# First tile of tokens gathered and weighted within the routed stage; its base, the weights and the first routed rows fetched ahead

## The chip, the cores and the metric

The kernel runs on one core of one Trainium2 chip. Its five engines have their own instruction streams and meet only through semaphores: TensorE (PE), VectorE (DVE), ScalarE (ACT), GpSimd (POOL) and SyncE (SP), of which SP and POOL here mainly start DMA transfers. The metric is device time in microseconds (us) of one execution, less being better.

## The reference

Two layers follow one another on x of shape (2, 2048, 512). The first is a mixture of experts with one shared expert and 8 routed ones, two chosen per token; the second is a gated recurrent unit (GRU) over 2048 steps.

```python
# layer 0, x1 = x + this
shared_out = einsum('nh,dh->nd', silu(x @ sw1.T) * (x @ sw3.T), sw2)
s = sigmoid(x @ router_w.T + t_bias); _, topk_idx = top_k(s + router_bias, 2)
gates = s_sel / (sum(s_sel) + EPS)
H = gelu(einsum('nd,ehd->enh', x, rw1)); O = einsum('enh,edh->end', H, rw2)
routed_out = einsum('end,ne->nd', O, combine)          # two rows of O per token, each times its gate
out = (shared_out + routed_out) / 3
# layer 1, result = x1 + this
xz, xr, xh = x1 @ W_z, x1 @ W_r, x1 @ W                # the "input shares"; vz, vr, vh = cond @ C + b
z, r = sigmoid(xz_t + h @ U_z + vz), sigmoid(xr_t + h @ U_r + vr)
h = (1 - z) * h + z * tanh(xh_t + r * h @ U + vh)
```

## The kernel before

The program is a row of blocks. In each block every engine runs its own list, and no engine enters the next block before all have left this one. Products in float32 accuracy are made of three products of a high and a low part, so each tile is "split" by ACT (high part) and DVE (the rest).

1. `opening` turns x and scores it for the router; `shared_expert` computes the shared expert, sorts the rows of x by expert into the HBM tensor `x_sorted` (9216 rows, 72 slots of 128), and stores x + shared/3 of tile i as `shared_t[i]`, the "base". A tile is 512 tokens; there are 8.
2. `turned_weights` (L670) transposes and splits the 32 units of the routed experts' weights, lying in `area` and `x_cols` (x_cols[:, 2] holds units 8 to 11). SP starts the last four loads there.
3. `routed_experts` (L718), the routed stage: for each of 72 slots SP loads 128 rows of `x_sorted` in a ring of four (L754), PE turns them (L776), ACT and DVE split them (L853, L896), PE multiplies (L788 to L792, L810 to L812), ACT keeps the product (L871) and POOL stores it to `routed_rows` (L765). When slot 4 is loaded, SP also starts the load of W_r and of the three C matrices, 1 MB each (L1836, L758). Behind the last slot PE makes the three condition products (L834), and ACT the gate bias (L889).
4. `input_shares` (L925), per tile i: POOL gathers the two routed rows of each token, for four parts a of 128 tokens, in 8 indirect DMAs (L1008); DVE multiplies the first by its gate (L1120) and adds the second times its gate (L1124), which together is the "mix"; PE turns the result (L1022), DVE adds the base (L1133, `make_x1`), ACT and DVE split it (L1060, L1139), and PE makes 12 sums (L1039 to L1041). The gathers of tile i+1 wait until tile i's mix is turned (L1006). PE turns the next tile's mix behind its sums 2, 3, 6 and 7 (`MIX_AT`). W_r, W_z and W are split in the same block (L1055, L1113), W_z and W after being loaded in it (L976). The U matrices are loaded once the three W are split (L979 to L981).
5. `gru` (L1197) does the recurrence, the second half of the time; the change does not touch it. `step_by_step` runs only where the result has not settled.

All order within a block is written by hand, as lists per engine with waits on semaphore counts.

## Time and profile before

| | us |
|---|---|
| median of 3 runs (lowest, highest) | 2115.15 (2112.32, 2115.18) |
| profiled execution, its own time | 2114.38 |
| span of the profiled execution, first to last instruction | 2112.7 |
| PE, PEld, DVE, ACT, POOL busy | 1913.0, 1633.6, 1235.1, 971.2, 191.5 |
| mean granted TensorE clock | 0.976 |

1.7 us of the profiled time lie outside the span. PE is busy for 91% of it, and what is left is about 200 us, spread over stages; the page's slices show where. The slices are 52.8 us each: the turned weights and the start of the routed stage lie in slices 12 and 13, the end of the routed stage and the start of the input shares in slice 18, where PE falls to 0.4. "PEclk" is the share of TensorE's full clock (2.4 GHz) that was granted; 0.50 is 1.2 GHz.

### The profile page before, as it was taken

Reading aid. Unit: us, or ns where it says so; the run is one execution under the profiler, and the core shown is the slowest. Engines: PE = TensorE matmul, PEld = TensorE weight load, DVE = VectorE, ACT = ScalarE, POOL = GpSimd, SP = SyncE. Lnnn points to the kernel's source line nnn. Section 1 sums busy time; section 2 is a strip of 40 time slices with the busy share of each in tenths; the row PEclk is TensorE's granted clock in tenths of the full one; section 3 lists DMA queues with packets and bytes.
Section 4 is the critical chain, followed back from the end, with each engine's and each line's share of the span. In section 5 each row is a group of like instructions: output and inputs, shape, how many; then the busy total and the mean of one; then the engine's idle time right before and its main releaser. Section 6 shows DMA issues by size and latency. Waiting matters only on the chain. (4 is left out here: it accounts for less than half of the span.)

```text
span 2112.7 us, 42840 instructions
## 1 busy us (share of the span) xinstructions
PE 1913.0 (91%) x17215; PEld 1633.6 (77%) x17215; DVE 1235.1 (58%) x2053; ACT 971.2 (46%) x1660; POOL 191.5 (9%) x244
## 2 busy tenths in 40 slices
PE   6899999999988999948989969888888888888887
PEld 5688888888877888727868848888888888888886
DVE  5462323222344555434555437888888888888887
ACT  5410111110134555422332426777777777777777
POOL 0037400000001111131311100000000000000000
PEclk9999999999999999979999979999999999999999
DMA  7487611101126444346665531111111111111111
GB/s 275 191 318 248 224 40 40 40 1 40 40 61 214 155 150 151 129 164 235 211 218 179 209 125 37 56 55 55 55 55 55 55 55 55 55 55 55 55 55 65
DMA packets 122664, 238.92 MB, mean 113 GB/s; under 512 B 26054, under 2 KB 59078, under 8 KB 116699
## 3 DMA queue, kind: packets, MB, share of 16 engines
q1 hardware_dynamic: 104026, 177.02, 24.4%
q0 software_dynamic: 18560, 60.83, 8.1%
q8 instruction: 53, 0.87, 0.2%
q14 instruction: 25, 0.20, 0.0%
HBM read 126.66 MB, written 111.15 MB: 113 GB/s over the span
## 5 line engine op out<-in xcount | busy, mean ns | idle before, releaser
L1293 PE MATMUL gate_b<-steps,u_hi 128*128 128x128 f16 x4096 | 255.0, 219 | 63.4 <-DVE steps L1600 59.2
L1293 PEld LDWEIGHTS gate_b<-steps,u_hi 128*128 128x128 f16 x4096 | 229.7, 98 | 87.8 <-DVE steps L1600 74.6
L1522 DVE TENSOR_TENSOR_SCAN h_b<-keep_b,gain_b 128x520 f32<-128x520 f32 (+1 forms) x224 | 278.2, 1242 | 15.4 <-DVE gain_b L1581 2.9
L619 DVE TENSOR_TENSOR work<-work,sh_factor 128x512 f32<-128x512 f32 x64 | 44.0, 688 | 348.3 <-PE sh_factor L415 328.4
L466 ACT ACTIVATE work<-sh_up 128x512 f32<-128x512 f32 x64 | 38.3, 598 | 446.6 <-PE sh_up L415 446.6
L1293 PE MATMUL gate_b<-h_b,u_hi 128*128 128x128 f16 x2560 | 164.0, 219 | 21.6 <-DVE h_b L1522 20.1
L1293 PEld LDWEIGHTS gate_b<-h_b,u_hi 128*128 128x128 f16 x2560 | 148.5, 97 | 35.8 <-DVE h_b L1522 31.4
L1452 ACT ACTIVATE cand_b<-gate_b 128x512 f32<-128x512 f32 (+1 forms) x224 | 133.9, 598 | 81.5 <-PE gate_b L1293 79.5
L1040 PE MATMUL in_bank<-in_x_lo,w_hi 128*128 128x512 f32 x384 | 153.4, 399 | 0.0
L1293 PE MATMUL gate_b<-rh_b,u_hi 128*128 128x128 f16 x2048 | 136.0, 219 | 1.0
L1293 PEld LDWEIGHTS gate_b<-rh_b,u_hi 128*128 128x128 f16 x2048 | 116.6, 98 | 15.6 <-issue 8.5
L1318 PE MATMUL gate_b<-share_in_b,ident_r 128*128 128x512 f32 x261 | 109.7, 462 | 20.6 <-DMA share_in_b<-input_shares 20.6
L1438 ACT ACTIVATE r_b<-gate_b 128x512 f16<-128x512 f32 (+1 forms) x160 | 95.5, 597 | 58.9 <-PE gate_b L1293 58.9
L1077 ACT ACTIVATE in_shares<-in_bank,gate_bias 128x512 f32<-128x512 f32 x48 | 32.8, 685 | 192.4 <-PE in_bank L1041 176.7
L896 DVE TENSOR_TENSOR hidden_parts<-rt_x_turn,hidden_parts 128x512 fp32r<-128x512 f32 x72 | 49.8, 692 | 107.7 <-ACT hidden_parts L853 107.7
L1446 ACT ACTIVATE z_b<-gate_b 128x512 f32<-128x512 f32 x128 | 76.5, 598 | 73.2 <-PE gate_b L1293 73.2
L1179 DVE TENSOR_SCALAR in_shares<-in_bank,gate_bias 128x512 f32<-128x512 f32 x48 | 35.8, 746 | 126.9 <-PE in_bank L1041 126.5
L1589 DVE TENSOR_TENSOR gain_b<-z_b,cand_b 128x512 f32<-128x512 f32 x128 | 88.0, 688 | 31.2 <-ACT cand_b L1452 29.5
L413 PE MATMUL sh_up<-shared_parts 128*128 128x512 f32 x256 | 100.4, 392 | 0.9 <-PEq L138 0.9
L414 PE MATMUL sh_up<-shared_parts 128*128 128x512 f32 x256 | 100.2, 391 | 0.0
L415 PE MATMUL sh_up<-shared_parts 128*128 128x512 f32 x256 | 100.1, 391 | 0.0
L413 PE MATMUL sh_out<-hidden_parts,shared_parts 128*128 128x512 f32 x256 | 99.7, 389 | 0.0
(245 smaller groups left out, 4391.5 us busy)
## 6 DMA issues: line engine op xcount, KB each, us to landing
share_in_b<-input_shares SPq DMA_DIRECT2D x34, 768.0 KB, 5.4
input_shares<-in_shares SPq DMA_DIRECT2D x24, 1024.0 KB, 4.0
x_sorted<-work SPq DMA_DIRECT2D x1, 18432.0 KB, 48.0
x_cols<-x_sorted SPq DMA_DIRECT2D x72, 256.0 KB, 2.6
routed_rows<-x_cols POOLq DMA_DIRECT2D x72, 256.0 KB, 2.4
work<-in_x_dram SPq DMA_DIRECT2D x8, 1024.0 KB, 5.6
work<-in_x_dram POOLq DMA_DIRECT2D x32, 256.0 KB, 3.2
shared_t<-x_cols SPq DMA_DIRECT2D x8, 1024.0 KB, 5.1
```

Of the source, the lines that this page charges most:

```text
L413: nc.tensor.matmul(to, a_hi, b_hi, start=begin and k == 0, stop=False)
L414: nc.tensor.matmul(to, a_hi, b_lo, start=False, stop=False)
L415: ins = nc.tensor.matmul(to, a_lo, b_hi, start=False, stop=end and k == len(slots) - 1)
L896: nc.vector.tensor_tensor(x_lo[n % 2], x_turn[n % 2][:], x_hi[n % 2].bitcast(F32), ALU.subtract).then_inc(x_split, 1)
L1040: nc.tensor.matmul(to, g.w_hi[:, c, k, cut], x_lo[q][:, k, :], start=False, stop=False)
L1293: ins = nc.tensor.matmul(to[:, m, :], weights[:, k, m * P:(m + 1) * P], columns[:, k, :], start=False, stop=m == KD - 1 and k == KD - 1, s ...
L1318: nc.tensor.matmul(bank[b][gate][:].rearrange("p k t -> p (k t)"), ident_r[:], share_in[b][:, gate].rearrange("p k t -> p (k t)").bitcast( ...
L1438: nc.scalar.activation((r16 if k <= EXACT else r)[b][:], bank[b][R][:], ACT.Sigmoid).then_inc(r_done[b], 1)
L1446: nc.scalar.activation(z[b][:], bank[b][Z][:], ACT.Sigmoid)
L1452: nc.scalar.activation((cand16 if coarse else cand)[b][:], bank[b][C][:], ACT.Tanh).then_inc(cand_done[b], 1)
L1522: return nc.vector.tensor_tensor_scan(flat(to), flat(keep), flat(gain), 0.0, ALU.mult, ALU.add)
L1589: nc.vector.tensor_tensor(after(gain[b]), z[b][:], cand[b][:], ALU.mult).then_inc(gain_done[b], 1)
```

## The change

Four rows of `x_sorted` slots are now loaded within `turned_weights`, once units 0 to 11 are turned, into x_cols[:, 2]. Behind the last store of the routed stage POOL issues the 8 gathers of tile 0 there, and DVE mixes them part by part as they land. SP fetches the base of tile 0 behind the last slot's turn, W_z behind the first condition product and W behind the second. For this the tiles change places: what was in x_cols[:, 0], [:, 1] and [:, 2] is spread anew over the same memory. In `input_shares` the lists of ACT and DVE begin in another order. New lines are numbered by the changed file.

```diff
@@ turned_weights, sync @@
                 load_units(sp, seat, views, TILES - 1, loaded)
+                sp.wait_ge(turned, GROUP * (TILES - HELD + 1))
+                for n in range(RING):
+                    sp.dma_start(g.x_in[n], g.x_sorted[n * ROWS:(n + 1) * ROWS, :]).then_inc(g.row_loaded[n], 16)
@@ routed_experts, tiles and semaphores @@
-        x_in, rows = [[x_cols[:, t, q] for q in range(RING)] for t in range(2)]
+        x_in, rows = g.x_in, [x_cols[:, 1, q] for q in range(RING)]
-        pre, bent = [[x_cols[:, 2, t, q * HR:(q + 1) * HR] for q in pair] for t in range(2)]
-        cross, cross_kept = x_cols[:, 2, 2, 0:HR], sem("cross_kept")
+        pre, bent = [[x_cols[:, 0, t, q * HR:(q + 1) * HR] for q in pair] for t in range(2)]
+        cross, cross_kept = x_cols[:, 0, 2, 0:HR], sem("cross_kept")
...
+        of_first, of_last, base = x_cols[:, 1], x_cols[:, 0], x_cols[:, TILES - HELD]
@@ routed_experts, sync @@
-                for n in range(SLOTS):
-                    if n >= RING:
-                        sp.wait_ge(x_turned, n - RING + 1)
+                for n in range(RING, SLOTS):
+                    sp.wait_ge(x_turned, n - RING + 1)
                     sp.dma_start(x_in[n % RING], tile(g.x_sorted, n)).then_inc(loaded[n % RING], 16)
                     if n == RING:
-                        ahead(sp)
+                        sp.dma_start(area[:, 0:KD], by_block(weights[0])).then_inc(g.w_loaded[0], 16)
...
+                sp.wait_ge(x_turned, SLOTS)
+                sp.dma_start(base, g.shared[0]).then_inc(g.base_loaded, 16)
+                for c in (1, 2):
+                    sp.wait_ge(rows_done, c)
+                    sp.dma_start(c_raw[c - 1], by_block(weights[c])).then_inc(g.w_loaded[c], 16)
@@ routed_experts, gpsimd, behind the last store @@
                 for q in range(RING):
                     pool.wait_ge(stored[q], 16 * (SLOTS // RING))
+                pool.wait_ge(h_turned, SLOTS)
+                pool.wait_ge(pre_done, SLOTS)
+                for a in range(TT):
+                    for c, to in enumerate((of_first, of_last)):
+                        nc.gpsimd.indirect_dma_start(
+                            to[:, a, :], None, g.routed, bass.IndirectOffsetOnAxis(ap=g.place[:, a, c:c + 1], axis=0)
+                            ).then_inc(g.gathered[a], 16)
@@ routed_experts, vector, behind the last join @@
+                for a in range(TT):
+                    dve.wait_ge(g.gathered[a], 16 * TOP_K)
+                    nc.vector.tensor_scalar(of_first[:, a, :], of_first[:, a, :], g.gate_of[:, a, 0:1], None, ALU.mult
+                                            ).then_inc(weighted, 1)
+                    dve.wait_ge(weighted, a + 1)
+                    nc.vector.scalar_tensor_tensor(of_first[:, a, :], of_last[:, a, :], g.gate_of[:, a, 1:2],
+                                                   of_first[:, a, :], ALU.mult, ALU.add)
@@ input_shares, tiles @@
-        base, x1 = area[:, KD:2 * KD], x_cols[:, 2]
-        w_raw = [area[:, 0:KD], x_cols[:, 0], x_cols[:, 1]]
+        base, x1 = x_cols[:, TILES - HELD], area[:, KD:2 * KD]
+        w_raw = [area[:, 0:KD], x_cols[:, 3], x_cols[:, 4]]
-        of_first, of_last = x_cols[:, 3], x_cols[:, 4]
+        of_first, of_last = x_cols[:, 1], x_cols[:, 0]
@@ input_shares, sync and gpsimd @@
-                sp.dma_start(base, g.shared[0]).then_inc(base_loaded, 16)
-                for c in range(1, 3):
-                    sp.dma_start(w_raw[c], by_block(weights[c])).then_inc(w_loaded[c], 16)
                 sp.sem_inc(stored, 3 * 16)
...
-                for i in range(TILES):
+                for i in range(1, TILES):
                     for a in range(TT):
-                        if i >= 1:
-                            pool.wait_ge(mix_turned, KD * i)
+                        pool.wait_ge(mix_turned, KD * i)
@@ input_shares, tensor @@
-                    if k == 0:
-                        pe.wait_ge(mixed, TT * (i + 1))
+                    if k == 0 and i >= 1:
+                        pe.wait_ge(mixed, TT * i)
@@ input_shares, scalar @@
-                nc.scalar.activation(table_in[:], g.ones[:, 0:1], ACT.Sigmoid)
...
                 split_w(0)
+                split(0)
                 for c in range(1, 3):
                     split_w(c)
-                split(0)
+                nc.scalar.activation(table_in[:], g.ones[:, 0:1], ACT.Sigmoid)
@@ input_shares, vector @@
-                for t in (keep0, gain0, guess):
-                    nc.vector.memset(t[:], 0.0).then_inc(cleared, 1)
...
-                split_w(0)
-                mix(0)
                 for k in range(KD):
                     make_x1(0, k)
+                split_w(0)
                 split(0)
+                for t in (keep0, gain0, guess):
+                    nc.vector.memset(t[:], 0.0).then_inc(cleared, 1)
                 for c in range(1, 3):
                     split_w(c)
```

SP's list around the start of the routed stage; `x_cols<-x_sorted` are the loads of slots, `area<-in_L_cond_W_r_dram` that of W_r. Before:

```order
45 L663 DMA x_cols<-in_L_cond_rw_dram 128x4x128 x4
46 L681 UNCONDITIONAL_BRANCH
47 L749 UNCONDITIONAL_BRANCH
48 L754 DMA x_cols<-x_sorted 128x512 x5
49 L1836 DMA area<-in_L_cond_W_r_dram 128x4x512
50 L758 DMA x_cols<-in_L_cond_C_r_dram 128x4x512
```

Now:

```order
45 L663 DMA x_cols<-in_L_cond_rw_dram 128x4x128 x4
46 L690 DMA x_cols<-x_sorted 128x512 x4
47 L681 UNCONDITIONAL_BRANCH
48 L757 UNCONDITIONAL_BRANCH
49 L761 DMA x_cols<-x_sorted 128x512
50 L763 DMA area<-in_L_cond_W_r_dram 128x4x512
```

Four of the five loads moved across the two branches, which are the block's end and the next one's start.

DVE's list from the end of the routed stage into the input shares; `of_first` and `of_last` are x_cols, `in_turned` is the turned mix. Before:

```order
544 L748 UNCONDITIONAL_BRANCH
545 L1105 UNCONDITIONAL_BRANCH
546 L1109 MEMSET in_keep 128x1028
547 L1109 MEMSET in_gain 128x1028
548 L1109 MEMSET in_guess 128x1028
549 L1113 TENSOR_TENSOR w_lo<-area,w_hi 128x2048
550 L1120 TENSOR_SCALAR x_cols<-x_cols,gate_of 128x512 x4
551 L1124 SCALAR_TENSOR_TENSOR x_cols<-x_cols,gate_of 128x512 x4
552 L1133 SCALAR_TENSOR_TENSOR x_cols<-in_turned,area 128x512 x4
553 L1139 TENSOR_TENSOR in_x_lo<-x_cols,hidden_parts 128x512 x4
554 L1113 TENSOR_TENSOR w_lo<-x_cols,w_hi 128x2048 x2
```

Now (the three pairs ahead of these two rows read like them):

```order
550 L945 TENSOR_SCALAR x_cols<-x_cols,gate_of 128x512
551 L948 SCALAR_TENSOR_TENSOR x_cols<-x_cols,gate_of 128x512
552 L756 UNCONDITIONAL_BRANCH
553 L1129 UNCONDITIONAL_BRANCH
554 L1156 SCALAR_TENSOR_TENSOR area<-in_turned,x_cols 128x512 x4
555 L1134 TENSOR_TENSOR w_lo<-area,w_hi 128x2048
556 L1162 TENSOR_TENSOR in_x_lo<-area,hidden_parts 128x512 x4
557 L1187 MEMSET in_keep 128x1028
558 L1187 MEMSET in_gain 128x1028
559 L1187 MEMSET in_guess 128x1028
560 L1134 TENSOR_TENSOR w_lo<-x_cols,w_hi 128x2048 x2
```

The mix moved ahead of the block's end, the rest of W_r's split behind the four additions of the base, and the memsets behind the split of x1.

## Rows read from the trace of the kernel before

**Rows 1.** Waits, 895 to 1210 us: who <- whom: us in all, times, longest.

```profile
PE in_turned L1022 <- DVE x_cols L1124: 37.6, 3, 21.0
```

**Rows 2.** Timeline at the start of the routed stage: start us, length, engine, line, operation [idle before <- releaser].

```profile
635.62 4.11 SPq L754 DMA_DIRECT2D x_cols<-x_sorted  x5
...
635.64 1.28 ACT L847 ACT_TABLE_LOAD   x1 [3.73 <-PEq L681]
...
636.93 0.20 ACT L847 ACTIVATE rt_table_in<-ones 128x1 f32<-128x1 f32 x1
...
638.27 1.97 PE L776 MATMUL rt_x_turn<-ident,x_cols 128*128 128x128 f32 x8 [6.99 <-DMA x_cols<-x_sorted]
...
639.42 0.60 ACT L853 ACTIVATE hidden_parts<-rt_x_turn 128x512 fp32r<-128x512 f32 x1 [2.28 <-PE rt_x_turn L776]
...
639.77 0.44 SPq L1836 DMA_DIRECT2D area<-in_L_cond_W_r_dram  x1
...
640.88 0.79 PE L788 MATMUL rt_up_sum<-routed_up,hidden_parts 128*128 x1 [0.65 <-DVE hidden_parts L896]
```

**Rows 3.** Timeline, the second stall of TensorE in the routed stage.

```profile
655.80 0.66 PE L776 MATMUL rt_x_turn<-ident,x_cols 128*128 128x128 f32 x4 [2.29 <-DMA x_cols<-x_sorted]
```

**Rows 4.** Windows: length, busy time of PE, PEld, DVE, ACT, POOL, PEclk, DMA share, GB/s.

```profile
633.00:634.00 1.00, 0.00 (x0) 0.00 (x0) 1.00 (x2) 0.00 (x0) 0.00 (x0) 0.93 0.00 0
...
638.00:644.00 6.00, 5.08 (x18) 4.21 (x19) 1.54 (x3) 1.19 (x2) 0.00 (x0) 0.50 0.84 270
...
642.00:656.00 14.00, 11.64 (x62) 9.26 (x62) 6.28 (x14) 5.25 (x12) 1.14 (x2) 0.92 1.03 380
...
645.00:895.00 250.00, 246.66 (x1418) 207.90 (x1416) 132.48 (x284) 126.27 (x285) 38.03 (x71) 1.00 0.46 157
```

**Rows 5.** Page, section 6: the store of one tile of routed rows.

```profile
routed_rows<-x_cols POOLq DMA_DIRECT2D x72, 256.0 KB, 2.4
```

**Rows 6.** Timeline, end of the routed stage to the first turn of tile 0.

```profile
896.21 0.54 POOL L765 DMA_DIRECT2D routed_rows<-x_cols  x1 [0.84 <-ACT x_cols L871]
...
910.82 1.28 ACT L1051 ACT_TABLE_LOAD   x1 [0.33 <-PEq L748]
...
911.44 0.99 POOL L1008 DMA_INDIRECT x_cols<-routed_rows,place  x1 [14.69 <-POOLq L748]
...
914.15 2.29 DVE L1113 TENSOR_TENSOR w_lo<-area,w_hi 128x2048 fp32r<-128x2048 f32 x1
...
915.28 1.98 POOL L1008 DMA_INDIRECT x_cols<-routed_rows,place  x1 [0.30 <-issue]
...
921.32 0.95 POOL L1008 DMA_INDIRECT x_cols<-routed_rows,place  x1 [0.30 <-issue]
...
926.92 1.67 DVE L1120 TENSOR_SCALAR x_cols<-x_cols,gate_of 128x512 f32<-128x512 f32 x4 [10.47 <-DMA x_cols<-routed_rows,place]
...
928.51 2.73 DVE L1124 SCALAR_TENSOR_TENSOR x_cols<-x_cols,gate_of 128x512 f32<-128x512 f32 x4
...
931.30 3.48 PE L1022 MATMUL in_turned<-ident,x_cols 128*128 128x128 f32 x16 [21.03 <-DVE x_cols L1124]
```

**Rows 7.** Line view of the gathers, L1008, all 64 of them.

```profile
DMA to landing us min/median/max: 3.3/4.5/7.7
```

**Rows 8.** Timeline, tile 0 to the turn of tile 1.

```profile
935.05 0.94 POOL L1008 DMA_INDIRECT x_cols<-routed_rows,place  x1 [12.79 <-PE in_turned L1022]
...
938.10 0.79 PE L1039 MATMUL in_bank<-hidden_parts,w_hi 128*128 128x512 f32 x1 [3.32 <-DVE in_x_lo L1139]
...
942.51 0.37 SPq L981 DMA_DIRECT2D area<-in_L_cond_U_r_dram  x1
...
946.11 0.95 POOL L1008 DMA_INDIRECT x_cols<-routed_rows,place  x1 [0.30 <-issue]
...
953.01 1.67 DVE L1120 TENSOR_SCALAR x_cols<-x_cols,gate_of 128x512 f32<-128x512 f32 x4 [10.53 <-DMA x_cols<-routed_rows,place]
...
957.39 1.12 PE L1022 MATMUL in_turned<-ident,x_cols 128*128 128x128 f32 x4 [9.29 <-DVE x_cols L1124]
```

More of the change, by code:

```diff
@@ L715, with routed_experts @@
 RING = 4
-def routed_experts(nc, g, up, down, area, x_cols, hid, conds, biases, ahead):
+def routed_experts(nc, g, up, down, area, x_cols, hid, conds, biases, weights):
     with ExitStack() as ctx:
@@ L736, in routed_experts @@
         up_sum, out_sum = [ps(f"up_sum{q}", [P, 2 * HR]) for q in pair], [ps(f"out_sum{q}", [P, D]) for q in pair]
-        loaded, stored = [[sem(f"{n}{q}") for q in range(RING)] for n in ("loaded", "stored")]
+        loaded, stored = g.row_loaded, [sem(f"stored{q}") for q in range(RING)]
+        of_first, of_last, base = x_cols[:, 1], x_cols[:, 0], x_cols[:, TILES - HELD]
+        weighted = sem("weighted")
+        by_block = lambda w: w.rearrange("(k p) n -> p k n", p=P)
         x_turned, x_high, x_split = sem("x_turned"), sem("x_high"), sem("x_split")
@@ L919, in _, with input_shares @@
                         join(n)
+                for a in range(TT):
[5 more added lines that the diff above has]
+                                                   of_first[:, a, :], ALU.mult, ALU.add)
 MIX_AT, MADE_AT = (2, 3, 6, 7), (5, 5, 7, 9)
-def input_shares(nc, g, area, x_cols, hid, w_first_loaded, weights, steps):
+def input_shares(nc, g, area, x_cols, hid, steps):
     with ExitStack() as ctx:
@@ L951, in input_shares @@
         u_loaded = sem("u_loaded")
-        w_loaded = [w_first_loaded] + [sem(f"w{c}_loaded") for c in range(1, 3)]
         hi_done, rest_done = sem("hi_done"), sem("rest_done")
@@ L997, in _ @@
                 sp.wait_ge(guess_stored, 16 * PER_TILE * TILES)
-                sp.wait_ge(base_loaded, 16 * TILES)
+                sp.wait_ge(base_loaded, 16 * (TILES - 1))
                 sp.wait_ge(x1_stored, 16 * TILES)
@@ L1049, in _ @@
                 act.sem_inc(kept_a, 3)
-                nc.scalar.activation(table_in[:], g.ones[:, 0:1], ACT.Sigmoid)
                 def split_w(c):
-                    act.wait_ge(w_loaded[c], 16)
+                    act.wait_ge(g.w_loaded[c], 16)
                     nc.scalar.activation(g.w_hi[:, c, :, :], w_raw[c], ACT.Copy).then_inc(hi_done, 1)
@@ L1116, in mix @@
                 def mix(i):
-                    dve.wait_ge(gathered, 16 * TT * TOP_K * (i + 1))
+                    dve.wait_ge(gathered, 16 * TT * TOP_K * i)
                     for a in range(TT):
@@ L1122, in mix @@
                     for a in range(TT):
-                        dve.wait_ge(weighted, TT * i + a + 1)
+                        dve.wait_ge(weighted, TT * (i - 1) + a + 1)
                         nc.vector.scalar_tensor_tensor(of_first[:, a, :], of_last[:, a, :], g.gate_of[:, TT * i + a, 1:2],
@@ L1129, in make_x1 @@
                     if k == 0:
-                        dve.wait_ge(base_loaded, 16 * (i + 1))
-                        if i >= 1:
+                        if i == 0:
+                            dve.wait_ge(g.base_loaded, 16)
+                        else:
+                            dve.wait_ge(base_loaded, 16 * i)
                             dve.wait_ge(x1_stored, 16 * i)
@@ L1800, in build @@
         base_stored = ctx.enter_context(nc.semaphore("base_stored"))
-        w_first_loaded = ctx.enter_context(nc.semaphore("w_first_loaded"))
+        g.w_loaded = [ctx.enter_context(nc.semaphore(f"w{c}_loaded")) for c in range(3)]
+        g.row_loaded = [ctx.enter_context(nc.semaphore(f"row_loaded{q}")) for q in range(RING)]
+        g.base_loaded = ctx.enter_context(nc.semaphore("first_base_loaded"))
+        g.gathered = [ctx.enter_context(nc.semaphore(f"first_gathered{a}")) for a in range(TT)]
         constants(nc, ctx, g)
@@ L1808, in build @@
         x_cols = sb("x_cols", [P, HELD, KD, TILE], F32)
+        g.x_in = [x_cols[:, TILES - HELD, q] for q in range(RING)]
         def seat(u):
@@ L1834, in build @@
             turned_weights(nc, g, seat, routed_units, loaded, part(0), part(1), base_stored)
-            routed_experts(nc, g, up, down, area, x_cols, hid, (c_r, c_z, c_c), (b_r, b_z, b_c),
-                           lambda eng: eng.dma_start(area[:, 0:KD], w_r.rearrange("(k p) n -> p k n", p=P)
-                                                     ).then_inc(w_first_loaded, 16))
+            routed_experts(nc, g, up, down, area, x_cols, hid, (c_r, c_z, c_c), (b_r, b_z, b_c), (w_r, w_z, w_c))
         g.square = area[:].bitcast(F16).rearrange("p s q -> p (s q)").rearrange(
@@ L1844, in build @@
             g.w_hi, g.w_lo = [sb(f"w_{s}", [P, 3, KD, D], F32R, weights) for s in ("hi", "lo")]
-            input_shares(nc, g, area, x_cols, hid, w_first_loaded, (w_r, w_z, w_c), (u_r, u_z, u_c))
+            input_shares(nc, g, area, x_cols, hid, (u_r, u_z, u_c))
         gru(nc, g, out)
```

## The prediction

> **What bounds the kernel now.** I read the waits first, then the timeline around the two block borders that the change touches, then windows for clock and DMA. PE is busy 91% of the span, so only what lets PE stand still counts, and only where PE itself is behind it. In the waits PE stands 37.6 us in three places for the mix of a tile [rows 1]. The timeline shows two of them: 21.03 us ahead of tile 0's turn at 931.30 [rows 6] and 9.29 us ahead of tile 1's at 957.39 [rows 8]. At the start of the routed stage PE stands 6.99 us for the first rows [rows 2] and 2.29 us more for slot 5 [rows 3]. These four are what the change can reach; the GRU behind them is untouched.
>
> **Term A, the start of the routed stage.** SP enters the block at 635.62 and starts slot 0; PE's first turn comes at 638.27, ACT's first split at 639.42, the first product at 640.88 [rows 2]. With slots 0 to 3 in place, PE turns at once. Its four transposes take half of 1.97 us for eight, so they end near 636.6, ahead of ACT, whose table load (1.28) and its trial (0.20 at 636.93) end at 637.13 [rows 2]. ACT's table is what is late next. The product follows ACT's start by 640.88 - 639.42 = 1.46, so it comes at 637.15 + 1.46 = 638.6, 2.3 us earlier. Then slot 5: its load is started behind W_r and the three C, and from 642 to 656 the DMA engines are busy throughout (share 1.03, 380 GB/s, rows 4), so it lands when 4 MB have passed. SP's list starts W_r behind slot 4, which waits for slot 0's turn; that turn ends near 636.6 in place of near 639.25 (half of the 1.97 us from 638.27), so the burst starts 2.65 us earlier, and W_r at 637.1 in place of 639.77 [rows 2]. Slot 5 lands earlier by the same, and PE with it: I take 2.6. Bounds: 0, if the prefetch itself delays the last units, and 4.6, if slot 5's wait of 2.29 goes too (2.3 + 2.3). I don't expect the delay: in the last stretch of the turned weights DMA is idle (0.00 from 633 to 634, rows 4), and the four loads start when 12 of the 32 units are turned.
>
> **Term B, tile 0's mix.** Before, the block ends with ACT's gate bias near 910.5, and ACT's next work follows 0.33 us behind the release (910.82). The gathers start at 911.44; the eighth starts at 921.32, DVE mixes from 926.92, its second kind from 928.51 for 2.73 us, PE turns at 931.30 [rows 6]. Now POOL's last store, started at 896.21 [rows 6], must land, 2.4 us [rows 5]: 898.6, and the first gather starts at 898.9. Two gathers are 1.25 us apart where nothing disturbs them (length 0.95 and 0.30 between). One, at 915.28, took 1.98, as the DVE split at 914.15 ran for 2.29 beside it; it ended 0.82 behind DVE's end [rows 6]. The new mixes of parts 0 to 2 run beside the later gathers, so I add one such delay, 1.0. Eighth start: 898.9 + 7 x 1.25 + 1.0 = 908.65. Landing: 3.3 at least, 4.5 median, 7.7 at most over 64 gathers [rows 7]; the eighth needed 926.92 - 921.32 = 5.6 beside three loads of 1 MB. Now W_z and W are spread over 900 to 910 and one is nearly through: I take 4.5, giving 913.15. Only the last part's mix is then left, one of each kind: 1.67 / 4 + 2.73 / 4 = 1.1. DVE ends at 914.25, PE turns about 0.4 later (the 0.33 above): 914.65. That is 16.6 us earlier. The condition products and their PE time stay where they are and hide the rest. Bounds: 19.1 with no delay and a landing of 3.3 (the gate bias at 910.5 would only allow 20.4); 11.4 with 3.5 of delay and a landing of 7.
>
> The Trainium skill's page SBUF — State Buffer, section "Who interferes with whom", says that a DVE instruction in a two-port mode, such as tensor_scalar, or with two SBUF inputs against a GpSimd instruction that reads SBUF, locks GpSimd out for its whole length. The delayed gather of rows 6 agrees. By it every mix beside a gather counts, three pairs of 1.1, and term B would be 2.3 us smaller: this speaks against the change, and it is inside the lower bound.
>
> **Term C, from tile 0's turn to tile 1's.** Call tile 0's turn T. Before, the first gather of tile 1 starts at T + 3.75 (935.05), the eighth at T + 14.8 (946.11), DVE mixes at T + 21.7 (953.01) and PE turns tile 1 at T + 26.1 (957.39) [rows 8]. PE has by then done three sums and stood for 9.29 us. DVE now splits the rest of W_r between the additions and the split of x1, so the first product comes 2.3 us later (the 2.29 of 914.15): T + 6.8 becomes T + 9.1, and the three sums end near T + 19.1 in place of T + 16.8. PE still waits then; the 2.3 us cost nothing under that cover, and would cost all of it if the cover went. The memsets, also moved ahead of W_z's split, delay the three splits' end and with it the load of the U matrices (942.51, T + 11.2) by their own 3.3 us (910.82 to 914.15 before) and the 2.3: T + 17. The eighth gather then starts ahead of the U loads and not behind them; before it took 6.9 to land (953.01 - 946.11). I take 5.2 now, between that and the median 4.5, so 1.7 us gained. DVE is free at about T + 17 and so ahead of the landing. Bounds: 3.6 gained with 3.3 to land; 3 lost, if DVE's splits beside these gathers delay three more of them by 1.0. The base of tile 1 is queued behind the U loads and is later by up to 6 us; it is wanted only three sums behind tile 1's turn, and the first three sums took 10 us (938.10 to 948.1).
>
> What is left costs nothing on the path: W_z and W are needed behind the fourth and eighth sum; the Sigmoid table (1.28 and 0.20) is loaded while PE makes the first sum.
>
> **Sum.** 2.6 + 16.6 + 1.7 = 20.9 us from the profiled execution's 2114.38, which is 0.8 below the runs' median of 2115.15: 2093.5 us. With all lower bounds, 11.4 + 0 - 3 = 8.4, it is 2106; with all upper ones, 4.6 + 19.1 + 3.6 = 27.3, it is 2087.
>
> **Rivals.** *1. The early gathers are slow.* They share the DMA engines with W_z and W, and POOL is held by the mixes. For it: the 5.6 us landing, and the delayed gather. Against it: 4 MB in some 14 us is 300 GB/s, and 380 were moved in rows 4. With 3 us of delay and 7 to land term B is 12: 2.6 + 12 + 1.7 = 16.3, so 2098.
>
> *2. Everything lands early.* Slot 5 no longer makes PE wait, and tile 1's gathers land in 3.5: 4.6 + 17.6 + 3.4 = 25.6, so 2088.8. Against it: the burst still holds 4 MB ahead of slot 5.
>
> *3. The gain is given back at the next wait.* The change brings tile 0 forward, but tile 1 is tied to something with a date of its own and PE only waits there longer, leaving A alone: 2112. Against it: tile 1's gathers are released by tile 0's turn, the U loads by splits behind it; nothing in rows 8 has a date of its own.
>
> *4. Slower: the clock.* TensorE got half clock from 638 to 644 (0.50) and full clock for the 250 us of slots behind it (1.00) [rows 4]; the two levels are 1.2 and 2.4 GHz. The change alters PE's activity just there: transposes first, then a wait for ACT, then products. If the clock stayed low until PE had no more pauses, each us at half clock costs near 0.5 us; the change would be slower once the clock stayed low for over 42 us of the slots, and low for 60 us, some 17 of the 72 slots, it would cost 30: 2114.4 - 20.9 + 30 = 2123. For it: the clock had fallen by 634 after PE's stop (0.93 from 633 to 634). Against it: the pauses of the stretch before are larger, and the clock rose all the same.
>
> **Chances.** Forecast (2090 to 2096) 0.58; rival 1 (2096 to 2104) 0.23; rival 2 (2086 to 2090) 0.13; rival 3 0.03; rival 4 0.03. A measurement here tells 0.2% from no change, 4.2 us, so faster is all but the last two: 0.94; same 0.03; slower 0.03. The range 2088 to 2101 leaves out the far ends of rivals 1 and 2 and the last two cases, near 0.15.
>
> **What would show it.** Right: ACT's first split at 637.2 and the first product at 638.6; PE's wait for slot 5 still there, 1.5 to 2.3 us; first gather of tile 0 at about 896.3 (898.9 less term A), eighth near 906, last mix ending near 911.6; first product of tile 0 9.1 us behind its turn; a wait of 4 to 6 us ahead of tile 1's turn, 24.4 us behind tile 0's; and the stretch from there to the end as long as before. Wrong: the last units of the turned weights later than before (A), gathers of 1.9 us in a row or a last landing over 6 us (B), U loads started ahead of tile 1's eighth gather or no wait left ahead of its turn, so that the 2.3 us count (C).

## The result, and the profile of the changed kernel

The changed kernel takes 2100.99 us (median of 4 runs, 2100.16 to 2104.91), against 2115.16 us for the kernel before on the same chip (2112.32 to 2115.7): ratio 0.9934, 95% interval 0.9922 to 0.9946. It is faster by 14.2 us where 20.9 were forecast. The time lies on the upper edge of the stated range (2088 to 2101): 2100.99 by the medians, 2101.2 if the ratio is put on the 2115.15 that the forecast started from. It is outside the forecast's own band (2090 to 2096), and in the band given to rival 1.

| | before | after |
|---|---|---|
| span of the profiled execution, us | 2112.7 | 2098.6 |
| PE, POOL busy, us | 1913.0, 191.5 | 1913.1, 192.9 |
| mean granted TensorE clock | 0.976 | 0.977 |
| last store of the routed stage starts | 896.21 | 892.35 |
| PE turns tile 0 (T) | 931.30 | 914.53 |
| PE turns tile 1 | 957.39 | 944.18 |

The work of the engines is the same; the 14.1 us between the spans are waits. The last three rows sort them by the prediction's terms. Term A: 896.21 - 892.35 = 3.9, forecast 2.6. Term B: 931.30 - 914.53 - 3.9 = 12.9, forecast 16.6. Term C: tile 1 is turned 29.65 behind tile 0 where it was 26.09, so 3.6 are lost where 1.7 were to be gained. The remaining 0.9 lie behind the turn of tile 1, spread over 1155 us; no run follows them up.

Term A, the changed kernel's timeline at the start of the routed stage (start us, length, engine, line, operation, [idle before <- releaser]):

```profile
635.52 1.94 PE L797 MATMUL rt_x_turn<-ident,x_cols 128*128 128x128 f32 x8 [4.40 <-PEq L681]
...
636.88 1.21 ACT L874 ACTIVATE hidden_parts<-rt_x_turn 128x512 fp32r<-128x512 f32 x2
637.00 0.43 SPq L763 DMA_DIRECT2D area<-in_L_cond_W_r_dram  x1
...
638.33 0.79 PE L809 MATMUL rt_up_sum<-routed_up,hidden_parts 128*128 x1 [0.88 <-DVE hidden_parts L917]
...
648.46 0.60 PE L797 MATMUL rt_x_turn<-ident,x_cols 128*128 128x128 f32 x4
651.94 0.42 PEld L797 LDWEIGHTS rt_x_turn<-ident,x_cols 128*128 128x128 f32 x4 [0.31 <-DMA x_cols<-x_sorted]
```

and its windows (length, busy time of PE, PEld, DVE, ACT, POOL, PEclk, DMA share, GB/s), at the start and over the slots behind it:

```profile
638.00:644.00 6.00, 5.67 (x19) 4.91 (x20) 2.36 (x5) 0.99 (x3) 0.00 (x0) 0.50 0.96 334
...
645.00:895.00 250.00, 248.62 (x1416) 207.29 (x1415) 131.81 (x283) 125.77 (x284) 38.95 (x72) 1.00 0.47 159
```

PE turns at once, ACT's table is what is late next, and the first product comes at 638.33, 2.55 earlier than in [rows 2] (2.3 were forecast). But slot 4 is turned at 648.46 where the kernel before had it at 649.92, only 1.5 earlier: the granted clock is 0.50 (1.2 GHz) until 644 in both kernels, so the work that PE does earlier is done at half clock. The 2.29 us wait for slot 5 [rows 3] has shrunk to 0.31, on the weight load alone, so PE turns slot 5 3.9 us earlier (651.94 against 655.80).

Term B, from the last store to tile 0's turn:

```profile
892.35 0.54 POOL L778 DMA_DIRECT2D routed_rows<-x_cols  x1 [0.82 <-ACT x_cols L892]
895.60 0.99 POOL L786 DMA_INDIRECT x_cols<-routed_rows,place  x1 [2.72 <-DMA routed_rows<-x_cols]
895.92 0.38 SPq L772 DMA_DIRECT2D x_cols<-in_L_cond_W_z_dram  x1
...
900.39 0.38 SPq L772 DMA_DIRECT2D x_cols<-in_L_cond_W_dram  x1
...
904.45 0.95 POOL L786 DMA_INDIRECT x_cols<-routed_rows,place  x1 [0.30 <-issue]
...
910.96 0.49 DVE L945 TENSOR_SCALAR x_cols<-x_cols,gate_of 128x512 f32<-128x512 f32 x1 [0.72 <-DMA x_cols<-routed_rows,place]
911.48 0.75 DVE L948 SCALAR_TENSOR_TENSOR x_cols<-x_cols,gate_of 128x512 f32<-128x512 f32 x1
...
914.53 3.84 PE L1047 MATMUL in_turned<-ident,x_cols 128*128 128x128 f32 x16 [8.12 <-PEq L756]
...
L756 POOLq DRAIN  x1: 15678/15678/15678, 898.6 to 898.6; - x1
...
L756 DVEq DRAIN  x1: 767/767/767, 911.5 to 911.5; - x1
```

The last two rows are the line view of the routed stage's block (length in ns min/median/max, first and last start in us): each engine's sequencer, the part that reads its list of instructions, ends a block with an instruction called a drain, and here no engine went on before the last of these was over. PE waited 8.12 us, for "PEq L756", the block's border. DVE's mix ends at 912.23 and its drain at 912.3; POOL's drain, begun at 898.6 while its queue still held gathers, lasts until 898.6 + 15.68 = 914.3. That is the last thing before PE. The last part needed 910.96 - 904.45 = 6.5 us to land, beside the loads of W_z and W.

Term C, from tile 0's turn to tile 1's:

```profile
918.64 0.94 POOL L1033 DMA_INDIRECT x_cols<-routed_rows,place  x1 [13.25 <-PE in_turned L1047]
919.01 2.28 DVE L1134 TENSOR_TENSOR w_lo<-area,w_hi 128x2048 fp32r<-128x2048 f32 x1
...
919.89 2.23 POOL L1033 DMA_INDIRECT x_cols<-routed_rows,place  x1 [0.30 <-issue]
...
923.80 0.80 PE L1064 MATMUL in_bank<-hidden_parts,w_hi 128*128 128x512 f32 x1 [5.43 <-DVE in_x_lo L1162]
...
926.17 3.77 POOL L1033 DMA_INDIRECT x_cols<-routed_rows,place  x1 [0.30 <-issue]
926.90 4.42 DVE L1134 TENSOR_TENSOR w_lo<-x_cols,w_hi 128x2048 fp32r<-128x2048 f32 x2
930.24 1.90 POOL L1033 DMA_INDIRECT x_cols<-routed_rows,place  x1 [0.30 <-issue]
931.35 0.37 SPq L1007 DMA_DIRECT2D area<-in_L_cond_U_r_dram  x1
...
932.44 0.95 POOL L1033 DMA_INDIRECT x_cols<-routed_rows,place  x1 [0.30 <-issue]
...
939.81 1.67 DVE L1141 TENSOR_SCALAR x_cols<-x_cols,gate_of 128x512 f32<-128x512 f32 x4 [8.49 <-DMA x_cols<-routed_rows,place]
...
944.18 1.12 PE L1047 MATMUL in_turned<-ident,x_cols 128*128 128x128 f32 x4 [10.16 <-DVE x_cols L1145]
```

Three of the eight gathers are held up, with lengths of 2.23, 3.77 and 1.90 in place of 0.95, and each of the three ends 0.82 us behind the end of a DVE split of W (of the pair at 926.90 the first ends at 929.13 and the second at 931.32). The eighth starts at T + 17.9, the U loads are started just ahead of it at T + 16.8, and it takes 7.4 us to land. The waits say the same in one row; against [rows 1] the 21.0 us of tile 0 are gone, and 8.1 us under another name have come in their place:

```profile
PE in_turned L1047 <- DVE x_cols L1145: 17.4, 2, 10.2
...
PE in_turned L1047 <- PEq L756: 8.1, 1, 8.1
```

### The profile page after: what moved, and what is told of

The parts are those of the page before. It is cut to its first block and busy times, and to the rows that moved or that the text cites. A ratio compares the mean times of both kernels' runs of the same rounds, so it can differ in the third digit from the quotient of the medians.

```text
span 2098.6 us, 42840 instructions
## 1 busy us (share of the span) xinstructions
PE 1913.1 (91%) x17215; PEld 1634.9 (78%) x17215; DVE 1236.0 (59%) x2053; ACT 970.7 (46%) x1660; POOL 192.9 (9%) x244
```

## The experiments

Where an experiment is an edit of the kernel before it says so; the others are edits of the changed kernel.

### The first rows alone, and everything but the first rows

The kernel before with the prefetch and the exchange of tiles that it needs; and the changed kernel without the prefetch.

```diff
@@ e1_first_rows_only, an edit of the kernel before: turned_weights, sync @@
+                sp.wait_ge(turned, GROUP * (TILES - HELD + 1))
+                for n in range(RING):
+                    sp.dma_start(g.x_in[n], g.x_sorted[n * ROWS:(n + 1) * ROWS, :]).then_inc(g.row_loaded[n], 16)
@@ routed_experts @@
-        x_in, rows = [[x_cols[:, t, q] for q in range(RING)] for t in range(2)]
+        x_in, rows = g.x_in, [x_cols[:, 1, q] for q in range(RING)]
...
@@ e2_no_early_rows: the first three + lines taken out of the changed kernel, and in routed_experts @@
-                for n in range(RING, SLOTS):
-                    sp.wait_ge(x_turned, n - RING + 1)
+                for n in range(SLOTS):
+                    if n >= RING:
+                        sp.wait_ge(x_turned, n - RING + 1)
```

> Of the change only the load of slots 0 to 3 ahead of the routed stage is made (and the tiles that this needs moved). Additive theory: the last store of the routed stage starts 3.9 us earlier than before (892.3 instead of 896.2), as in the whole change, and nothing behind it moves, so the time is 2115.2 - 3.9 = 2111.3. Rival: slot 5's wait only went because of something in the rest of the change; then 2.5 us, 2112.6. By either PE no longer waits 2.29 us for slot 5 or still does, which the profile shows.

> The change without the load of slots 0 to 3 ahead: they are loaded at the start of the routed stage as before. Additive theory: 3.9 us slower than the change, 2104.9, the first gather of tile 0 at 899.5 and all behind it as in the change. Rival: the two parts overlap and this is within 1 us of the change.

Measured: the first rows alone give 2111.93 us (10 runs) against 2114.96 (13 runs), ratio 0.9985 (0.9976 to 0.9995), some 3 us. Without them the rest gives 2105.0 us, ratio 0.9955 (0.9938 to 0.9971), some 9.5 us. Together 12.7, near the 14.2 of the whole change, so the terms add up as far as these intervals can tell. The timeline of the first kernel at slot 5, and its next wait at tile 0:

```profile
650.32 0.66 PE L778 MATMUL rt_x_turn<-ident,x_cols 128*128 128x128 f32 x4 [0.65 <-DMA x_cols<-x_sorted]
...
926.18 3.87 PE L1024 MATMUL in_turned<-ident,x_cols 128*128 128x128 f32 x16 [21.15 <-DVE x_cols L1126]
```

The gain of term A is not given back at tile 0: PE waits 21.15 us there, as before (21.03). Slot 5 still costs 0.65 here. The profiled pair was a lucky one for term A: the stage of the turned weights begins at another time in each execution (its first turn lies between 611.40 and 614.84 us over the traces), and slot 5 makes PE wait 0.61 to 1.39 us in the traces of all other kernels with the prefetch. Counted from that first turn to the last store, the kernel before took 282.35 us and e2_no_early_rows 282.23, the changed kernel 278.65, and the nine other traces with the prefetch 279.30 to 280.04. Term A is thus about 2.8 as a rule, and 3.7 in the pair.

### What holds tile 0 at the block's border

Here are two ways to explain that PE turns 2.3 us behind the end of DVE's mix: POOL's drain sets the border (theory 1), or DVE's work and its drain do. The mixes are left out of the routed stage, and their waits kept, so tile 0's rows are not weighted:

```diff
@@ e3_no_early_mix: routed_experts, vector @@
                 for a in range(TT):
                     dve.wait_ge(g.gathered[a], 16 * TOP_K)
-                    nc.vector.tensor_scalar(of_first[:, a, :], of_first[:, a, :], g.gate_of[:, a, 0:1], None, ALU.mult
-                                            ).then_inc(weighted, 1)
-                    dve.wait_ge(weighted, a + 1)
-                    nc.vector.scalar_tensor_tensor(of_first[:, a, :], of_last[:, a, :], g.gate_of[:, a, 1:2],
-                                                   of_first[:, a, :], ALU.mult, ALU.add)
```

> The change with DVE's eight mixing instructions of tile 0 left out (its waits for the gathers stay, and tile 0's routed part is then not weighted and lacks its second row). Theory 1, POOL's own drain at the block's end sets the border: DVE is done at 910.9 in place of 912.2, yet POOL's drain still ends near 914.3 and PE turns tile 0 at 914.5, as in the change. Theory 2, the border follows DVE's last instruction by 2.3 us: PE turns at 913.2. Theory 3, the mixes hold up POOL and its drain: the drain ends 2 us or more earlier.

Measured: 2101.3 us (one run), no better than the change. Line view of the border and the turn behind it:

```profile
L756 POOLq DRAIN  x1: 15295/15295/15295, 900.5 to 900.5; - x1
...
L756 DVEq DRAIN  x1: 19/19/19, 912.8 to 912.8; - x1
...
916.05 3.84 PE L1042 MATMUL in_turned<-ident,x_cols 128*128 128x128 f32 x16 [7.49 <-PEq L756]
```

DVE is through at 912.8 and PE turns at 916.05, right behind 900.5 + 15.3 = 915.8. The border stands 9.7 us behind the start of the eighth gather (906.35) with no mix at all. With the mixes it is 10.1 in the change, and 9.4 to 9.7 in the traces of e2, e4 and e5, so the mixes cost nothing that can be seen. Theory 1 holds.

Is it then the landing of the gathers that the drain waits for, or work of its own? POOL is made to wait for all landings ahead of the block's end:

```diff
@@ e6_wait_before_drain: routed_experts, gpsimd, behind the gathers @@
+                for a in range(TT):
+                    pool.wait_ge(g.gathered[a], 16 * TOP_K)
```

> The change with POOL waiting for all 8 gathers of tile 0 to land ahead of the routed stage's end. Theory 1, POOL's drain runs alongside the transfers and ends 3.0 to 3.4 us behind the last landing whatever it waits for: PE turns tile 0 about 10 us behind the eighth gather's start, as in the change. Theory 2, the drain takes some 6 us of its own once it begins, as behind the last store before the change (5.93 us with all stores landed): it ends near 12.5 us behind the eighth gather's start and the kernel is 2.5 us slower.

Measured: 2106.36 us (one run), 5 us slower than the change. The border accounts for 2.9 of them, 13.0 us behind the eighth gather's start in place of 10.1; the stage of the turned weights began 1.1 later in this execution, and the routed stage took another 1.1 longer.

```profile
L756 POOLq DRAIN  x1: 6585/6585/6585, 912.8 to 912.8; - x1
...
919.66 3.84 PE L1049 MATMUL in_turned<-ident,x_cols 128*128 128x128 f32 x16 [11.04 <-PEq L756]
```

With everything landed at 912.8 the drain still takes 6.6 us. So it takes time of its own behind the gathers, theory 2; what it does in it no run shows. The same could have been read from the kernel before, at the same border, with no gather in it. There the drain lasts from 898.8, when all stores have landed, to 904.7, and the condition products hide it. At the end of the turned weights, where POOL had started no transfer, its drain took 0.04 us in both kernels.

```profile
L748 POOLq DRAIN  x1: 5927/5927/5927, 898.8 to 898.8; - x1
```

### W_z and W loaded behind the routed stage again

Everything of the change is kept but the early start of these two loads (1 MB each).

```diff
@@ e7_w_loads_late: routed_experts, sync @@
-                for c in (1, 2):
-                    sp.wait_ge(rows_done, c)
-                    sp.dma_start(c_raw[c - 1], by_block(weights[c])).then_inc(g.w_loaded[c], 16)
@@ input_shares, sync @@
+                for c in (1, 2):
+                    sp.dma_start(w_raw[c], by_block(g.late_w[c])).then_inc(g.w_loaded[c], 16)
                 sp.sem_inc(stored, 3 * 16)
...
```

> The change with the loads of W_z and W started in the input shares again. Theory 1, they share the DMA engines with tile 0's gathers: the eighth gather lands in 4.5 us or less and not 6.5, and POOL's drain ends earlier by the same 2 us, so PE turns tile 0 near 8 us behind the eighth gather's start and not 10. Theory 2, the landing of 6.5 is the gathers' own: nothing changes there. Behind that W_z and W come late here and cost PE a wait ahead of its fourth or eighth sum, so the total tells nothing.

> The kernel of e7_w_loads_late, which had one run of 2097.64 us, timed in rounds. Theory 1, starting W_z and W early cost the change 2 to 3 us net: about 2098 us against 2101 of the changed kernel. Rival, the one run was lucky, since executions differ by some us in the stage of the turned weights: 2100.5 to 2101.5 us.

Measured: 2097.64 us in the first run, and 2099.52 (2098.11 to 2101.14, 4 runs) when the kernel was measured again, ratio 0.992 (0.9903 to 0.9936), between the two theories of the second expectation. By the times alone that can't be told from the change (0.9922 to 0.9946); the traces can tell. In the first run:

```profile
905.06 0.95 POOL L783 DMA_INDIRECT x_cols<-routed_rows,place  x1 [0.30 <-issue]
...
908.73 0.49 DVE L942 TENSOR_SCALAR x_cols<-x_cols,gate_of 128x512 f32<-128x512 f32 x1 [1.46 <-DMA x_cols<-routed_rows,place]
...
912.89 3.84 PE L1046 MATMUL in_turned<-ident,x_cols 128*128 128x128 f32 x16 [6.22 <-PEq L756]
```

The last gather lands in 3.7 us in place of 6.5, and the border stands 7.8 us behind its start in place of 10.1. The second trace has 905.48 and 913.31, again 7.8. Against the change the two loads cost the border 2.2 us, and 1.6 to 1.9 against e2, e4 and e5, which keep them early too. Loading them late costs nothing that I can see: W_z and W are still there in time (ACT waits 0.57 and 1.05 for them in the second trace, with PE busy on the sums of W_r).

### What holds tile 1

Theory 1: the DVE splits of W_z and W hold POOL while it works on the gathers. Rival: it is the U loads, started ahead of the eighth gather, that slow it. One kernel changes SP's order alone; the other also puts DVE's splits and memsets behind the mix of tile 1.

```diff
@@ e5_base_before_u: input_shares, sync (as in e4) @@
-                sp.wait_ge(rest_done, 3)
-                for c in range(3):
-                    sp.dma_start(u_raw[c], by_block(steps[c])).then_inc(u_loaded, 16)
                 for i in range(TILES):
...
                         sp.dma_start(base, g.shared[i + 1]).then_inc(base_loaded, 16)
+                    if i == 0:
+                        sp.wait_ge(rest_done, 3)
+                        for c in range(3):
+                            sp.dma_start(u_raw[c], by_block(steps[c])).then_inc(u_loaded, 16)
@@ e4_splits_behind_mix: the above, and input_shares, vector @@
                 split(0)
-                for t in (keep0, gain0, guess):
-                    nc.vector.memset(t[:], 0.0).then_inc(cleared, 1)
-                for c in range(1, 3):
-                    split_w(c)
                 for i in range(TILES):
                     b = i * B // TILES
                     if i < TILES - 1:
                         mix(i + 1)
+                    if i == 0:
+                        for c in range(1, 3):
+                            split_w(c)
+                        for t in (keep0, gain0, guess):
+                            nc.vector.memset(t[:], 0.0).then_inc(cleared, 1)
```

> The change with DVE's splits of W_z and W and the three memsets of the input shares put behind the mix of tile 1, and SP's store of x1 and load of tile 1's base put ahead of its loads of the U matrices. Theory 1, the splits hold up tile 1's gathers (lengths 3.77 and 1.90 in the change) and the U loads their landing: the eighth gather starts 15 us behind tile 0's turn and not 17.9, lands in 4.5 to 5.5 and not 7.4, PE turns tile 1 near 24 us behind tile 0 and not 29.6, time 2101 - 5 = 2096. Theory 2, the landing is long for its own reasons: 2 to 3 us gained, 2098.5. If W_z's split is now late for PE's fourth sum, PE waits there and part is given back.

> The change with only SP's store of x1 and load of tile 1's base put ahead of its loads of the U matrices; DVE's order is that of the change. Theory 1 (DVE's splits beside the gathers are what made the way from tile 0's turn to tile 1's long): lengths of 3.77 and 1.90 stay among tile 1's gathers, the eighth still starts 17.9 us behind tile 0's turn, and with the U loads still in flight it lands in about 7: 0 to 1 us gained of the 7.4 of the run with splits behind the mix. Theory 2 (it was the transfers): the eighth lands in 4.5, 3 us gained, 2098.

Measured: SP's order alone gives 2100.97 us, ratio 0.9936 (0.9919 to 0.9952), which is the change itself; the eighth gather still starts at T + 17.9. With the splits moved too it is 2093.57 us, ratio 0.9903 (0.9887 to 0.992), 7.4 us better than the change. Timeline of the latter:

```profile
915.19 3.84 PE L1048 MATMUL in_turned<-ident,x_cols 128*128 128x128 f32 x16 [7.81 <-PEq L756]
...
920.55 2.23 POOL L1034 DMA_INDIRECT x_cols<-routed_rows,place  x1 [0.30 <-issue]
...
929.34 0.95 POOL L1034 DMA_INDIRECT x_cols<-routed_rows,place  x1 [0.30 <-issue]
...
932.82 1.68 DVE L1142 TENSOR_SCALAR x_cols<-x_cols,gate_of 128x512 f32<-128x512 f32 x4 [8.41 <-DMA x_cols<-routed_rows,place]
...
937.20 0.66 PE L1048 MATMUL in_turned<-ident,x_cols 128*128 128x128 f32 x4 [1.25 <-DVE x_cols L1146]
```

Only the gather beside the split of W_r is still held (2.23). The eighth starts at T + 14.2 and lands in 3.5 us, and the splits, and with them the U loads, now come behind it; tile 1 is turned at T + 22.0 with 1.25 us of wait. So theory 1 holds for the 3.7 us of the start. The 3.9 us of the landing came with the same edit, because the U loads wait for the splits (941.57 here). That they are its cause is likely, and not shown apart: SP's order alone left them at 932.12, ahead of the eighth gather at 933.22, and the landing at 7.1. No run has the U loads behind the gathers and the splits ahead of them.

The shorter wait pays a second time, in TensorE's clock. Windows of the change and of e4_splits_behind_mix, from the turn of tile 1 on:

```profile
944.00:947.00 3.00, 2.82 (x9) 2.44 (x10) 0.79 (x2) 0.00 (x0) 0.00 (x0) 0.50 1.02 431
...
937.00:940.00 3.00, 2.80 (x14) 2.38 (x15) 3.00 (x3) 0.00 (x0) 0.00 (x0) 1.00 0.02 5
```

After 10.16 us of wait PE has half clock (0.50), and its next turn comes 4.9 us behind the first (949.09); after 1.25 us of wait the clock is full, and it comes 3.3 us behind (940.49). These 1.6 us are part of the 7.4, beside the 7.6 by which tile 1's turn follows tile 0's sooner. The execution profiled for e4 loses 1.0 again in term A (279.7 us to the last store where the change's took 278.65).

### Tile 0 turned within the routed stage

If the border can't be had earlier, PE can use the time in front of it. On top of e4_splits_behind_mix the turn of each part follows its mix within the routed stage, into four PSUM banks that both stages share.

```diff
@@ e8_turn_early: routed_experts, tensor, behind the condition products @@
...
+                for a in range(TT):
+                    pe.wait_ge(first_mixed, a + 1)
+                    for k in range(KD):
+                        nc.tensor.transpose(g.first_turned[k][:, a * P:(a + 1) * P], of_first[:, a, k * P:(k + 1) * P],
+                                            g.ident[:])
@@ input_shares, tensor @@
-                for k in range(KD):
-                    turn_mix(0, k)
+                pe.sem_inc(mix_turned, KD)
...
@@ e10_both_orders: e8_turn_early with the edit of e7_w_loads_late @@
```

> The run with splits behind the mix, and besides PE turns tile 0's mix within the routed stage, part by part into four PSUM banks, while POOL drains. Theory 1 (POOL's drain sets the block's end): the turn fits ahead of the drain's end, the next block starts where it did and DVE adds the base at once, tile 1's gathers start some 3.5 us earlier: 2093.6 - 3.5 = 2090. Theory 2 (the end follows DVE's last work): the turn pushes the end out by 1 us and 1 to 2 us are gained, 2092.

> This is e8_turn_early (splits of W_z and W behind the mix of tile 1, tile 0 turned within the routed stage) with the loads of W_z and W started where the kernel before has them, behind the routed stage. Theory 1, these loads slow tile 0's last gathers and POOL's drain by about 2 us, and in this order of the splits nobody needs W_z and W before tile 1's turn: the last of tile 0's gathers lands in 3.7 us in place of 6.5, the drain of POOL ends near 911.5 to 912.5, and the kernel takes about 2086.5 us. Rival, the two loads now lie beside tile 1's gathers, the eighth lands in 6 to 7 us in place of 3.8, and the gain is given back: 2088.5 to 2090 us.

Measured: e8_turn_early 2088.66 us (2088.03 to 2091.72), ratio 0.9882 (0.9866 to 0.9899), the fastest of all; e10_both_orders 2093.65 us (2092.07 to 2093.74) beside a kernel before at 2116.08, ratio 0.9892 (0.9875 to 0.9909). The two can't be told apart by ratio, so what the late loads gave the border is not gained here. The timeline of e8_turn_early, at the border and at tile 1:

```profile
914.38 2.48 DVE L1166 SCALAR_TENSOR_TENSOR area<-first_turned,x_cols 128x512 f32<-128x512 f32 x4 [2.47 <-PEq L1061]
...
925.19 0.95 POOL L1043 DMA_INDIRECT x_cols<-routed_rows,place  x1 [0.30 <-issue]
...
928.99 1.67 DVE L1150 TENSOR_SCALAR x_cols<-x_cols,gate_of 128x512 f32<-128x512 f32 x4 [7.48 <-DMA x_cols<-routed_rows,place]
```

and of e10_both_orders:

```profile
911.18 0.38 SPq L1010 DMA_DIRECT2D x_cols<-in_L_cond_W_z_dram  x1
911.40 2.48 DVE L1165 SCALAR_TENSOR_TENSOR area<-first_turned,x_cols 128x512 f32<-128x512 f32 x4 [3.10 <-PEq L1060]
...
922.21 0.95 POOL L1042 DMA_INDIRECT x_cols<-routed_rows,place  x1 [0.30 <-issue]
...
930.90 1.67 DVE L1149 TENSOR_SCALAR x_cols<-x_cols,gate_of 128x512 f32<-128x512 f32 x4 [12.37 <-DMA x_cols<-routed_rows,place]
```

The border comes 3.0 us earlier in the second (911.4 against 914.4) and the eighth gather of tile 1 too. Only 1.3 of this are the loads' doing: the turned weights began 1.7 earlier in that execution (611.52 against 613.22). The eighth gather takes 8.7 us to land where it took 3.8. From the border to the landing 4.9 us more pass, and the gain is lost and 1.9 us more, or 3.6 if only the 1.3 are counted as gain. This is the rival of that run's expectation. The windows from the border to the landing fit it, of e8_turn_early:

```profile
919.00:925.00 6.00, 3.43 (x8) 2.75 (x9) 2.52 (x5) 4.34 (x4) 4.67 (x5) 0.50 1.00 412
```

and of e10_both_orders:

```profile
911.00:916.00 5.00, 0.00 (x0) 0.00 (x0) 4.60 (x5) 3.99 (x5) 3.56 (x3) 0.53 0.66 220
916.00:922.00 6.00, 3.41 (x9) 2.75 (x10) 2.53 (x5) 1.91 (x1) 4.69 (x5) 0.54 0.98 341
922.00:931.00 9.00, 6.56 (x29) 4.94 (x27) 0.10 (x1) 4.67 (x5) 0.95 (x1) 1.00 0.86 350
```

The last column is GB/s, the one before it the share of the DMA engines. With the late loads they are busy nearly throughout from 916 to 931. 5 x 220 + 6 x 341 + 9 x 350 GB/s come to 6.3 MB, of which 2 are W_z and W, against 4.2 MB from 914 to 929 in e8_turn_early. At 350 GB/s 2 MB are 6 us, in a stretch that is 4.9 us longer. With the later landing PE waits 6.71 us ahead of tile 1's turn in place of 0.83, and the clock is at 0.50 behind it (935 to 938) where it was at 1.00 (933 to 936): PE's next turn comes 4.8 us behind the first and not 3.3.

## Why the prediction missed

**What bounds the kernel** was read rightly: the engines' work is unchanged, and the four waits named are where the time came from. Of the 20.9 us forecast 6.8 are missing from the span. Term C lacks 5.3 and term B 3.7; term A gave 1.3 more than forecast, and 0.9 came from behind tile 1's turn.

**Term A** (2.6; measured 3.9 in this pair, about 2.8 over the traces) was right as a rule, in size and in what sets it: W_r's load starts 2.77 us earlier (637.00 against 639.77, forecast 2.65), and the first product came at 638.33 (forecast 638.6). Wrong was the wait for slot 5, kept at 1.5 us at least; it went from 2.29 to between 0 and 1.4. One reason can be worked out. Both kernels run at half clock until 644, and of the 2.55 us that PE is ahead at the first product only 1.46 are left at slot 4, while slot 5's load comes 2.77 sooner. That leaves 2.29 + 1.46 - 2.77 = 1.0 us of wait, an estimate from these rows. In the profiled pair slot 5 came sooner still. DMA was busier from 638 to 644 (share 0.96 against 0.84 in [rows 4]), so the burst had fewer gaps; that this is why is argued, not shown. That this pair gained 3.9 is luck.

**Term B** (16.6; measured 12.9) is short by 3.7 us, which the rows split as follows. Counted from the last store, the first gather starts 0.6 later than the 2.7 forecast (3.25). The eight gathers run at an undisturbed 1.25: 8.85 us from first to eighth where 9.75 was forecast, so the added delay of 1.0 did not happen (in the other traces it is 0.1 to 0.4). The last landing took 6.5 and not 4.5, 2.0 lost; e7_w_loads_late shows that W_z and W are the reason. The last mix is 1.27 and not 1.1. The step that failed in its mechanism is the one I gave a clause: "PE turns about 0.4 later (the 0.33 above)". PE turned 914.53 - 912.23 = 2.3 us later, 1.9 lost. The 0.33 was read at a border where ACT was last and POOL's drain had been over for 6 us; the change put POOL's gathers last. The drain also means that the sum followed the wrong engine: e3 and e6 show that POOL's own end decides, not the landing and the mix behind it, and that faster mixes would have given nothing. (The bounds of this term don't follow from its parts, which give 18.8 and 11.6 and not 19.1 and 11.4; nothing hangs on it.)

The Trainium skill's page SBUF — State Buffer, section "Who interferes with whom", by which each mix beside a gather holds it up, would have taken 2.3 us off term B. Here the gathers of tile 0 kept their 0.95 us, but only one started under a multiplication of the mix (903.19, under the one from 902.84 to 903.32), near its end. In the eight other traces with these mixes each gather that started under a multiplication ended 0.82 us behind it, with lengths of 0.96 to 1.20. So the traces agree with the rule, and it costs a gather 0.25 us at most where the prediction's reading of it had 1.1 per pair. Of a tensor_tensor with two SBUF inputs the same section says that it contends with GpSimd's reads. That agrees with every trace: lengths of 2.23, 3.77 and 1.90 for gathers under a split of W, and 1.36 for one under a split of x1 in the kernel before (936.30). The three gathers that started beside a memset in the kernel before kept 0.95 to 0.99. The sixth gather of tile 1 in the changed kernel (926.17) also started beside a memset, and 0.73 us ahead of the split of W_z that it then had to wait for; why a gather that has started is still caught no run shows.

**Term C** (+1.7; measured -3.6, beyond its lower bound of -3) failed where it says that "the eighth gather then starts ahead of the U loads". I moved the splits of W_z and W on DVE by 5.6 us in the sum, and used that for PE's first product and the U loads, but not for the gathers. At T + 12.4 to T + 16.8 they now stand right on top of the sixth and seventh gather. These three held gathers have 1.28 + 2.82 + 0.95 = 5.05 us above their 0.95 each. Before, from first to eighth gather took 11.06 us, 2.3 above seven spacings [rows 8]; that leaves 2.7 lost, and the eighth starts at T + 17.9 and not T + 14.8 (the other 0.4 is the later first gather). It thereby fell behind the U loads, and landed in 7.4 and not 5.2. Both were named as signs of error, and the bound shows that the direction had been seen and its size held too small. The step that the 2.3 us of the late W_r split cost nothing was right: the first product came at T + 9.3 (forecast 9.1), and PE still waited 10.16 us.

**The rivals.** Rival 1 gave 2098 by slow early gathers; half of it came true (landing 6.5), the other half (POOL held by the mixes) did not, and its place was taken by a drain it didn't name. Rival 2 is out: the last gathers landed in 6.5 and 7.4 us, and only slot 5's wait went, in this pair. Rival 3 is out: PE's next wait did not swallow the gain (e1). Rival 4 is out: the clock was granted in full (1.00) over the 250 us of slots. It is at 0.50 again from about 910 to 926 and 938 to 947, around the waits ahead of tiles 0 and 1. The kernel before has such stretches too, around its longer waits there.

## What to carry to other kernels

When DMA work of GpSimd is moved to the end of a block, its sequencer's drain becomes part of the path: look it up in the line view of the block's end, for the engine that will be last and not for the one that is last now. Where one engine's list is put in another order, lay the moved instructions over all others that read the same memory at the new time, not only over their consumers. And a load that is moved earlier needs a place in the DMA queues as well: here W_z and W cost 1.6 to 2.2 us beside tile 0's gathers, and moved back behind the border in the faster kernel they cost more than they gave, beside tile 1's. Where a wait of TensorE shrinks from 10 us to 1, look at the clock behind it as well: here that gave another 1.6 us.

## What the runs showed of the hardware

- The drain of POOL at a block's end: 0.04 us where POOL had started no transfer, 5.9 with only landed stores behind it, 6.6 with only landed gathers (e6). Begun while gathers run, it ends 6.6 us behind the end of the last gather on POOL without the loads of W_z and W (e7, e10), and 8.0 to 8.9 beside them. What it does in that time no run shows.
- A gather of routed rows that is held ends 0.82 us behind the end of the DVE instruction that held it. This was so for the splits of W (2.28 us, two inputs in SBUF, and they keep that length), for those of x1 (0.69 us) and for the multiplications of the mix (0.48 us). Three gathers that started beside a memset (0.92 us) in the kernel before were not held.
- Landing of the same 256 KB gather as DVE sees it: 3.5 to 3.8 us without a load of weights beside it, 6.5 beside W_z and W, 7.4 beside the U matrices, 8.7 in e10, whose gathers of tile 1 run beside W_z and W.
- TensorE's granted clock: behind waits of 6.7 to 10.2 us ahead of tile 1's turn it was 0.50 (e10, the change), behind waits of 0.83 and 1.25 us it stayed at 1.00 (e8, e4). The next turn came 4.8 to 4.9 us behind the first at the one level and 3.3 at the other.
